# Swapping the two products of the third step of each Strassen pair in a Mamba block

### Which function is being tuned?

```python
h = x * jax.lax.rsqrt(jnp.mean(x * x, axis=-1, keepdims=True) + EPS) * norm_w
proj = jnp.einsum('bsd,od->bso', h, in_proj_w)        # the products of the change
gate = proj[..., :D_INNER]
hBC = proj[..., D_INNER:D_INNER + CONV_DIM]
dt = proj[..., D_INNER + CONV_DIM:]
hBC = jax.nn.silu(causal_conv(hBC, conv_w, conv_b))   # first tap, three taps, silu
...
y = (Y_diag + Y_off).reshape(b, S, H_M, P_M)[:, :s] + D_res
yg = y * jax.nn.silu(gate)
...
out = jnp.einsum('bsd,od->bso', y, out_proj_w)
```

### Which lines change?

In each of the 30 pairs TensorE runs the product over S4, which completes the pair's first tile, ahead of the product over S3. Both still follow the same wait, and the two signals go with their products. The programs of the other engines are as before.

```diff
             def third_products(j):
                 late_b, early_a, _late_a, _early_b = banks(j)
                 pe.wait_ge(u4_ready, j - FAST + 1)
+                product(j, early_a, S4, h_block(1, early), False).then_inc(tile_done, 1)
                 product(j, late_b, S3, t_block(2), False).then_inc(p7_done, 1)
-                product(j, early_a, S4, h_block(1, early), False).then_inc(tile_done, 1)
```

### Where does the old version spend its time?

How to read it: one execution, slowest core, us unless ns; L and a number is a source line. 1 busy time by engine, 2 the same in 40 slices (tenths; PEclk the granted TensorE clock), 3 DMA queues, 4 the chain that set the end, 5 groups by cost and what they waited for, 6 DMA issues and landing times.

```text
span 727.0 us, 11794 instructions; the slowest of 8 cores (721.4 to 727.0 us)
## 1 busy us (share of the span) xinstructions
PE 699.2 (96%) x4071; PEld 600.6 (83%) x4071; DVE 569.1 (78%) x904; ACT 556.5 (77%) x887; POOL 596.8 (82%) x427
## 2 busy tenths in 40 slices
PE   6989999999999999999999999999999999999886
PEld 5768788878888888888888888888888888888875
DVE  2696776778887798878878897879888897888754
ACT  5858867788787878788777888887878788888651
POOL 2369998989978999979978999979978999976721
PEclk8999999999999999999999999999999999999899
DMA  7423124142222424142222424252312414221990
GB/s 208 146 60 131 31 73 135 55 146 72 88 59 88 145 74 146 59 145 73 88 73 88 141 77 131 62 154 76 93 68 91 155 38 141 58 75 62 268 314 17
DMA packets 38299, 76.39 MB, mean 105 GB/s; under 512 B 4704, under 2 KB 5216, under 8 KB 38240
## 3 DMA queue, kind: packets, MB, share of 16 engines
q1 hardware_dynamic: 38240, 75.63, 33.6%
HBM read 75.29 MB, written 0.33 MB: 104 GB/s over the span
## 4 chain that ended last, share of the span: by engine, by line
PE 52%; DVE 20%; ACT 10%; issue 7%; POOL 6%; DMA 2%; SPq 2%; DVEq 0%; ACTq 0%; POOLq 0%
PE proj L1717 26%; DVE conv L1312 16%; PE misc L1671 10%; PE turn L1830 4%; ACT conv L960 3%; PE proj L1671 3%; PE turn L1828 2%; SPq L615 2%; POOL wo_lo L759 1%; DMA f_down_raw<-w_down 1%; PE misc L1882 1%; PE misc L1880 1%; PE misc L1881 1%; ACT decay L1010 1%; ACT g_hi L1022 1%
## 5 line engine op out<-in xcount | busy, mean ns | idle before, releaser
L1312 DVE SCALAR_TENSOR_TENSOR conv<-proj,par,conv 128x1023 f32<-128x1023 f32 (+2 forms) x216 | 275.7, 1281 | 55.4 <-ACT conv L960 49.3
L731 POOL TENSOR_TENSOR hs_lo<-hs_f,hs_hi 128x896 fp32r<-128x896 f32 x63 | 135.9, 2157 | 19.0 <-ACT hs_hi L995 19.0
L960 ACT ACTIVATE conv<-proj,par 128x1024 f32<-128x1024 f32 x72 | 86.5, 1202 | 24.6 <-PE proj L1717 24.2
L1717 PE MATMUL proj<-h_hi,w_hi 128*128 128x512 f32 x240 | 96.2, 401 | 0.7 <-POOL s_lo L686 0.5
L1717 PE MATMUL proj<-h_lo,w_hi 128*128 128x512 f32 x240 | 94.8, 395 | 0.0
L966 ACT ACTIVATE conv<-conv 128x1024 f32<-128x1024 f32 x72 | 76.5, 1062 | 15.0 <-DVE conv L1312 14.8
L1384 DVE TENSOR_TENSOR hs_f<-turn,weight 128x512 f32<-128x512 f32 (+1 forms) x128 | 73.5, 616 | 15.8 <-PE turn L1830 15.8
L741 POOL TENSOR_TENSOR g_lo<-g_raw,g_hi 128x512 fp32r<-128x512 f32 x64 | 81.0, 1300 | 0.0
L1717 PE MATMUL proj<-t_hi,w_hi 128*128 128x512 f32 x180 | 76.1, 423 | 4.7 <-ACT proj L905 4.7
L686 POOL TENSOR_TENSOR s_lo<-s_raw,w_hi 128x1024 fp32r<-128x1024 f32 x30 | 74.9, 2496 | 0.0
L683 POOL TENSOR_TENSOR w_lo<-w_raw,w_hi 128x768 fp32r<-128x768 f32 x30 | 55.4, 1847 | 22.5 <-ACT w_hi L882 22.5
(11 more groups left out here) (241 smaller groups left out, 1869.0 us busy)
## 6 DMA issues: line engine op xcount, KB each, us to landing
w_raw<-in_w SPq DMA_DIRECT2D x72, 256.0 KB, 3.1
g_raw<-in_w SPq DMA_DIRECT2D x64, 256.0 KB, 3.7
wo_raw<-out_w SPq DMA_DIRECT2D x56, 256.0 KB, 3.9
decay<-cs_rows SPq DMA_DIRECT2D x16, 512.0 KB, 4.2
f_in_raw<-w_in SPq DMA_DIRECT2D x11, 512.0 KB, 13.8
f_down_raw<-w_down SPq DMA_DIRECT2D x11, 256.0 KB, 15.3
xs<-x SPq DMA_DIRECT2D x4, 512.0 KB, 7.0
w_c<-in_w SPq DMA_DIRECT2D x8, 256.0 KB, 2.6
```

The lines of the kernel that those rows point to most:

```text
L731: nc.gpsimd.tensor_tensor(hs_lo[:, p % 2, :, part], hs_f[:, p % 2, :, part], hs_hi[:, p % 2, :, part].bitcast(F32), ALU.subtract).then_inc ...
L960: nc.scalar.activation(conv[:, k % CONV_SLOTS, :], proj[bank_of(k)][:, :], ACT.Identity, scale=tap_col(g, ct, TAPS - 1), bias=bias_col(g, ...
L1312: nc.vector.scalar_tensor_tensor(dst[:, back:], src[:, 0:TOKENS - back], tap_col(g, ct, TAPS - 1 - back), dst[:, back:], ALU.mult, ALU.add)\
L1717: ins = nc.tensor.matmul(dst, (quarter_hi, quarter_lo)[a](j, n, i), tokens[b](i), start=start and i + a + b == 0, stop=i + a == 2, skip_gr ...
```

### How fast was the old version?

| | |
|---|---|
| median of three runs | 728.27 us |
| the profiled execution, its time | 728.87 us |
| its span on the slowest core | 727.0 us |
| PE busy | 699.2 us (96%) |
| DVE busy | 569.1 us (78%) |
| ACT busy | 556.5 us (77%) |
| POOL busy | 596.8 us (82%) |
| granted TensorE clock, mean of that core | 0.989 |

### What did the forecast say?

The prediction took TensorE, nearly gapless in the Strassen pairs except for seed-copy stalls, as the bound: 728.3 - 1.2 (chain gain, three times) + 0.5 (later taps) = 727.6 us, range 725.4 to 730.4.

### Did it help?

The kernel now needs 1.2% more time.

The kernel became slower: the ratio of its times to those of before is 1.0119, with a 95% interval of 1.0098 to 1.0141, which, on the median of all five runs of before, is 727.65 x 1.0119 = 736.3 us and lies above the range of the prediction. Two of its five runs took 735.72 and 736.71 us; in the other three (794 to 802 us) one die had a lower clock than the other, and such runs are left out of every ratio here.

A forecast was written before the change was run, and what follows sets the result against it.

The forecast's parts named there:

- the 1.40 us of the swap: Strassen pairs: first tile complete 1.40 us earlier, but VectorE's sum L1412 ahead of the taps waits for both products.
- the pair behind which a chain ends in a seed stall: Pair at 451 us: taps follow the sum at about 454.9 us, 0.4 us gained; three times, about 1.2 us.
- the pair after it: Pair at 468 us: sum near 471.0 us, VectorE free at about 472.9 us, before the taps at 473.37 us: nothing lost.
- the pairs with low parts or output sums and less room: Where these stand behind VectorE's sum: taps some 0.4 us later, mostly off the path; 0.5 us taken back.
- late taps matter through the next pair's seed copy: TensorE's seed copy (L905) waits for VectorE's six taps; its weight loads stood 8.6 us in 18 stalls.
- The slower case of the prediction: 13 pairs with a low part: taps 0.4 us late, TensorE stalls in half or more, 731 us; chance of slower 0.23.

### Why was the prediction wrong?

The prediction was 727.6 us, about as before, and the kernel took 736.3 us (ratio 1.0119). **The main cause is in three of the 30 pairs, one in nine: there TensorE stalls 1.95 us ahead of the next pair's first product, since VectorE's taps of the first tile, which still read that product's bank, start 2.37 us late; and behind some of these stalls the granted clock falls to 0.50.** In these three pairs VectorE's program has, between the shared sum and the taps, both a low part (L1454, what rounding took off the output product's operand) and the group sum (L1472, which adds a finished group's output to the accumulator). With the swap in these three pairs alone the kernel took 1.0125 times the time of before; with it in the 27 others, 0.9991 times (interval 0.9980 to 1.0003). Below, a period is the time of nine pairs, after which the engines' programs repeat; it holds one of the three pairs.

Point by point:

- **That the taps would not gain the 1.40 us of the swap, because VectorE's sum stands ahead of them and waits for the second of the two products: right.** VectorE's waits for the product over S3 rose from 2.9 to 29.2 us.
- **That the pair behind which a chain ends in a seed stall would gain some 0.4 us, three times in the run: right in kind, too large in size.** In the trace after, its sum started at 458.62 us and the taps followed at 459.23 us, 0.64 us behind the end of the products (458.59 us); before it was 455.32 - 454.06 = 1.26 us. The stall of 0.49 us in the next pair is gone. With the swap in the 27 pairs alone the period of nine pairs went from 160.9 to 160.65 us: 0.25 us for each of three periods, where 0.4 us was forecast.
- **That in the pair after it the low part behind the sum would cost nothing: right.** There the sum waited 1.70 us and the taps still waited for ScalarE (0.61 us).
- **That the pairs with low parts or output sums and less room would have their taps 0.4 us later, mostly off the path, for 0.5 us in all: this step failed.** It was the term of +0.5 us, and three of these pairs alone cost 5.8 to 10.3 us. It lumped together pairs that had different work behind the sum, and it priced the worst of them without reading its rows. That pair has a low part of 1.12 us and the group sum behind the shared sum. The taps came 2.37 us later, of which 1.41 us are the later sum and 0.96 us are the group sum's own growth from 1.96 to 2.92 us.
- **That late taps matter through the next pair's seed copy: incomplete, and this made the same step look harmless.** The first tile's three taps free the bank of the next pair's first product, too. VectorE had 0.39 us of room there; 2.37 - 0.39 = 1.98 us, and the stall is 1.95 us. The account of the kernel ahead of the prediction names the seed copy's banks alone, too.
- **The slower case of the prediction, 731 us from taps 0.4 us late in 13 pairs with a low part: not what happened.** With the swap everywhere but in the three pairs the period became shorter, not longer; the three pairs lost it all.

What a stall costs, by the periods of nine pairs: 160.9 us before, 162.8 to 162.9 us with the stall at full clock, 164.3 to 164.4 us with the clock's fall behind it. Three periods give 5.8 to 10.3 us, and the kernel lost 8.7 us.

The group sum grew through GpSimd. It has two operands in SBUF, and in 292 of the 293 cases, over six kernels and eight cores, in which it started while GpSimd was running an instruction, it ended 0.54 to 0.56 us behind that one's end; where GpSimd ran nothing it took 0.74 to 0.75 us. In the three pairs it met GpSimd's subtractions: the one over w_raw before, and the longer one over s_raw (2.41 us) after the change, which had started 0.05 us ahead of it. With the group sum put ahead of the low part, it met the first one again, took 1.59 us, the stall shrank to 0.63 us and the ratio to 1.0023, though VectorE still waited 1.70 us for S3. The Trainium skill says on its page "SBUF — State Buffer", in the section "Who interferes with whom", that a VectorE instruction with two SBUF inputs contends with a GpSimd instruction that reads SBUF, that the ports they share are an exclusive lock, and that issue order decides who blocks. By that rule a group sum issued behind GpSimd's instruction has to wait for its end, and this case's traces agree: the ends stand 0.54 to 0.56 us behind GpSimd's.

That TensorE's order alone was not the harm is shown by the run with the swap in all pairs and VectorE's shared sum moved behind the low part and the group sum in the three pairs: ratio 1.0006 (0.9995 to 1.0016), without the 1.95 us stall. Its period of 161.05 us is above the 160.65 us of the swap in 27 pairs, as the last product's weight load then waits 0.28 us for the sum. The clock's fall belongs to the stall: between 100 and 660 us it came behind 14 of the 24 stalls of 1.95 us (three on each of eight cores), behind 10 of 24 with the swap in the three pairs alone, and never, on any core, in the four kernels without such stalls. Why it came behind some and not behind others stays open: TensorE was busy throughout the 3 us ahead of every one.

### What carries over to other kernels?

When a producer's outputs are reordered, read the consumer's program order: an instruction that now waits longer holds up everything written behind it, and the price is set by the pair with the most work behind it, not by the mean pair. For each late result list every consumer and its room, the buffer that it frees among them; here the seed copy was looked at and the next product's bank was not. An elementwise operation on VectorE whose inputs both lie in SBUF has no fixed length beside a busy GpSimd, so shifting it by 1.4 us may move it into a longer instruction of the other engine.

### What was not expected of the hardware?

- The group sum L1472 (128x512, two tensors and a column read from SBUF) took 0.74 to 2.92 us in one execution, with the same shape. The low part next to it, with one input in PSUM, took 1.11 to 1.13 us each time.
- Behind a TensorE stall of only 1.95 us the clock could be lowered: the granted clock was 0.50 from 444 to 446 us, matmuls over 512 columns started 0.42 us apart instead of 0.23, and the fall cost 1.5 us, nearly as much as the stall. It came behind 14 of 24 such stalls, and behind none of the 24 stalls of 0.62 to 0.64 us in the kernel with the group sum ahead of the low part.
